# Threshold corrections of two neighbouring units in one chain on GpSimd, and the first count one step after the guess

### What is the reference?

```python
draft = jnp.einsum('bhqd,bhkd->bhqk', qr, kr)
draft = draft + jnp.where(causal_future, neg, 0.0)
num_remain = max(min(Sq, 128), Sq - int(Sq * 0.9))          # 128
_, draft_indices = jax.lax.top_k(draft, num_remain)
mask = full(neg); mask = mask.at[b, h, s, draft_indices].set(0.0)
scores = jnp.einsum('bhqd,bhkd->bhqk', qr, kr) / np.sqrt(HD) + mask
attn = jax.nn.softmax(scores, axis=-1)
out = jnp.einsum('bhqk,bhkd->bhqd', attn, v)
```

### What was edited?

Guess, exponentials, statistics and scores move one step earlier, so that the first count (still 6 ahead) comes a step after the guess (now 7 ahead). The four corrections of a step, each for its own unit, become two: one for the two neighbouring units whose fourth and third counts were just made, one for those whose second and first counts were just made. A correction works on 128x8 numbers instead of 128x4, or on 128x4 where one of the two units has `qt == 0`. The first correction now takes the same ten operations as the others; the guess gains a memset that zeroes its old error.

```diff
-    AHEAD = 7
+    AHEAD = 8
...
-            def move(c):
+            def correct(step_unit, units, moved):
+                first, n = units[0] % SLOTS, len(units)
+                settle = chain()
+                new, old = (error[:, (step_unit + x) % 2, first:first + n, :] for x in range(2))
+                excess, turn, sq, move, rate, level = (
+                    x[:, first:first + n, :] for x in (surplus, turn_back, square, by, slope, thr))
+                settle(t.tensor_tensor(new, count[:, first:first + n, :], excess, ALU.subtract))
+                t.tensor_tensor(turn, new, old, ALU.mult)
+                settle(t.tensor_tensor(sq, new, new, ALU.mult))
+                t.tensor_scalar(turn, turn, 0.0, 0.5, ALU.is_ge, ALU.max)
+                settle(t.tensor_scalar(sq, sq, 4 * WITHIN * WITHIN, None, ALU.is_gt))
+                t.tensor_tensor(rate, rate, turn, ALU.mult)
+                settle(t.tensor_tensor(move, new, sq, ALU.mult))
+                settle(t.tensor_tensor(move, move, rate, ALU.mult))
+                settle(t.tensor_scalar(move, move, -0.5, 1.0, ALU.max, ALU.add))
+                t.tensor_tensor(level, level, move, ALU.mult).then_inc(moved, 1)
+
+            def move(c, moved):
                 def stage(ii, u):
-                    wait_apart(pool, counted[c], k + 1, pool_passed)
-                    ... (ten operations for c > 0, four for c == 0)
+                    units = [v for v in (u, u + 1) if v % TT]
+                    for v in units:
+                        wait_apart(pool, counted[c - (v - u)], searched(ii, v) + 1, pool_passed)
+                    correct(u + c, units, moved)
                 return stage

             def step(has):
-                has(first_guess, 6)
-                has(move(3), 3)
-                has(move(2), 4)
-                has(move(1), 5)
-                has(move(0), 6)
+                has(first_guess, 7)
+                has(move(3, moved_near), 3)
+                has(move(1, moved_far), 5)
...
                     if c == 0:
-                        act.wait_ge(exped, after(ii * UNITS + u + 1))
+                        act.wait_ge(guessed, searched(ii, u) + 1)
+                        act.wait_ge(exped, after(n + 1))
+                    elif c == 3:
+                        act.wait_ge(moved_near, n)
+                    else:
+                        act.wait_ge(moved_far, n + c - 1)
...
-                has(exponentials, 6)
+                has(exponentials, 7)
...
-                dve.wait_ge(moved[4], searched(ii, u) + 1)
+                dve.wait_ge(moved_near, ii * UNITS + u + 1)
...
-                has(statistics, 7)
+                has(statistics, 8)
...
-                has(scores, 7)
+                has(scores, 8)
```

More of the change, by code:

```diff
@@ L523, in attend_layer0 @@
         slope = m.sbuf("slope", [P, SLOTS, R0])
-        count = m.sbuf("count", [P, SLOTS, 5, R0])
-        error = m.sbuf("error", [P, SLOTS, 2, R0])
-        tmp = m.sbuf("tmp", [P, SLOTS, 5, 4, R0])
+        count = m.sbuf("count", [P, SLOTS, R0])
+        exact = m.sbuf("exact", [P, R0])
+        surplus = m.sbuf("surplus", [P, SLOTS, R0])
+        error = m.sbuf("error", [P, 2, SLOTS, R0])
+        tmp = m.sbuf("tmp", [P, SLOTS, 4, R0])
+        turn_back = m.sbuf("turn_back", [P, SLOTS, R0])
+        square = m.sbuf("square", [P, SLOTS, R0])
+        by = m.sbuf("by", [P, SLOTS, R0])
         missing = m.sbuf("missing", [P, R0])
@@ L547, in attend_layer0 @@
         exped = m.sem("exped")
-        moved = m.sems("moved", 5)
+        guessed = m.sem("guessed")
+        moved_near = m.sem("moved_near")
+        moved_far = m.sem("moved_far")
         counted = m.sems("counted", 4)
@@ L619, in _ @@
             start_ahead(pe, *attended)
-            pe.wait_ge(consts_ready, 6)
+            pe.wait_ge(consts_ready, 6 + SLOTS)
             def scores(ii, u):
@@ L711, in below @@
                 wait_apart(dve, exped, after(n + 1), passed)
-                dve.wait_ge(moved[4], searched(ii, u) + 1)
+                dve.wait_ge(moved_near, ii * UNITS + u + 1)
                 for j in range(R0):
                     last = nc.vector.tensor_scalar(junk[:, j, 0:L], exps[slot][:, j, 0:L], thr[:, slot, j:j + 1], None,
-                                                   ALU.is_ge, ALU.add, accum_out=count[:, slot, 4, j:j + 1])
+                                                   ALU.is_ge, ALU.add, accum_out=exact[:, j:j + 1])
                 last.then_inc(step_done, 1)
@@ L729, in select @@
                 dve.wait_ge(step_done, 2)
-                nc.vector.tensor_scalar(missing[:], count[:, slot, 4, :], -1.0, float(KEEP), ALU.mult, ALU.add)\
+                nc.vector.tensor_scalar(missing[:], exact[:], -1.0, float(KEEP), ALU.mult, ALU.add)\
                     .then_inc(step_done, 1)
@@ L796, in step @@
                 has(select, 2)
-                has(statistics, 7)
-            dve.wait_ge(consts_ready, 6)
+                has(statistics, 8)
+            dve.wait_ge(consts_ready, 6 + SLOTS)
             turns(dve, step)
@@ L811, in _ @@
             t.memset(euler[:], math.e).then_inc(consts_ready, 1)
+            for slot in range(SLOTS):
+                t.memset(surplus[:, slot, :], (slot % TT + 1) * P - 2 * TARGET).then_inc(consts_ready, 1)
             def chain():
@@ L832, in first_guess @@
                 settle = chain()
-                var, dev, shift, sd = (tmp[:, slot, 0, x, :] for x in range(4))
+                var, dev, shift, sd = (tmp[:, slot, x, :] for x in range(4))
+                t.memset(error[:, (u + 1) % 2, slot, :], 0.0)
                 t.tensor_tensor(dev, st[:, :, 1], st[:, :, 4], ALU.subtract)
@@ L846, in first_guess @@
                 settle(t.tensor_tensor(sd, sd, shift, ALU.add))
-                t.tensor_tensor(thr[:, slot, :], euler[:], sd, ALU.pow).then_inc(moved[0], 1)
-            def move(c):
-                def stage(ii, u):
[L853 to L857, removed]
-                    wait_apart(pool, counted[c], k + 1, pool_passed)
[L859 to L876, removed]
@@ new lines, in first_guess @@
+                t.tensor_tensor(thr[:, slot, :], euler[:], sd, ALU.pow).then_inc(guessed, 1)
+            def correct(step_unit, units, moved):
[14 more added lines that the diff above has]
+                t.tensor_tensor(level, level, move, ALU.mult).then_inc(moved, 1)
@@ L904, in stage @@
                 def stage(ii, u):
-                    slot, qt = u % SLOTS, u % TT
+                    slot, qt, n = u % SLOTS, u % TT, ii * UNITS + u
                     if qt == 0:
@@ L908, in stage @@
                     L = (qt + 1) * P
-                    act.wait_ge(moved[c], searched(ii, u) + 1)
                     if c == 0:
-                        act.wait_ge(exped, after(ii * UNITS + u + 1))
+                        act.wait_ge(guessed, searched(ii, u) + 1)
[4 more added lines that the diff above has]
+                        act.wait_ge(moved_far, n + c - 1)
                     for j in range(R0):
@@ L914, in stage @@
                                                     bias=thr[:, slot, j:j + 1], scale=-1.0,
-                                                    accum_out=count[:, slot, c, j:j + 1])
+                                                    accum_out=count[:, slot, j:j + 1])
                     last.then_inc(counted[c], 1)
@@ L1866, in constants @@
         density = math.exp(-z * z / 2) / math.sqrt(2 * math.pi)
-        guess[row % P, row // P] = z / 2, 0.5 / ((row + 1) * density)
+        guess[row % P, row // P] = z / 2, -0.25 / ((row + 1) * density)
     iota8 = np.broadcast_to(np.arange(TOP, dtype=np.float32), (P, R0, TOP)).copy()
```

### What does the profiler show before the change?

The page is one execution under the profiler, slowest core; times in us unless marked ns, Lnnn a source line. Parts: engine busy times, 40 slices in busy tenths (PEclk is TensorE's granted clock), DMA queues, the critical chain, the costliest instruction groups (busy, mean ns, idle before and its releaser), DMA issues. The chain is left out here.

```text
span 3982.9 us, 51920 instructions
## 1 busy us (share of the span) xinstructions
PE 3105.5 (78%) x14297; PEld 2406.0 (60%) x14329; DVE 2097.6 (53%) x5097; ACT 1866.9 (47%) x4928; POOL 1442.3 (36%) x4637
## 2 busy tenths in 40 slices
PE   7646664566666664666689999899999999999977
PEld 5435554555555553555444444588888888888843
DVE  3367777777777777777751111234344443434345
ACT  3488886788888885887020010232222323223211
POOL 1277776677777775776010000011010110101000
PEclk9855555555555555555599999999999999999978
DMA  6500000000000000000210000000000000000000
GB/s 174 162 20 17 17 15 11 17 17 17 17 17 16 10 17 16 17 9 1 87 53 0 0 0 0 32 16 27 11 16 26 11 16 26 11 16 11 0 28 26
DMA packets 84987, 99.59 MB, mean 25 GB/s; under 512 B 4932, under 2 KB 62664, under 8 KB 82144
## 3 DMA queue, kind: packets, MB, share of 16 engines
q1 hardware_dynamic: 84708, 97.11, 7.7%
HBM read 67.73 MB, written 29.36 MB: 24 GB/s over the span
## 5 line engine op out<-in xcount | busy, mean ns | idle before, releaser
L913 ACT ACTIVATE a_junk_act<-a_exps,a_thr 128x256 bf16<-128x256 f32 (+2 forms) x1536 | 923.5, 614 | 147.3 <-POOL a_thr L847 145.2
L667 PEld LDWEIGHTS a_ps_o<-v_all,a_pT 128*128 128x128 f32 x2560 | 575.7, 333 | 21.6 <-issue 17.8
L667 PE MATMUL a_ps_o<-v_all,a_pT 128*128 (+1 forms) x2560 | 570.2, 367 | 16.0 <-ACT a_pT L926 16.0
L1531 POOL TENSOR_TENSOR a_probs<-a_probs,a_rinv 128x1024 f32<-128x1024 f32 x64 | 121.4, 1897 | 1117.4 <-DVE a_rinv L1557 1117.4
L631 PE MATMUL a_ps_s<-a_kT,a_qT 64*128 64x384 f32 (+3 forms) x512 | 118.9, 562 | 503.7 <-ACT a_exps L899 489.9
L631 PEld LDWEIGHTS a_ps_s<-a_kT,a_qT 64*128 64x128 f32 x512 | 64.3, 309 | 553.9 <-ACT a_exps L899 532.2
L714 DVE TENSOR_SCALAR_CACHE_REDUCE a_junk<-a_exps,a_thr 128x384 uint8<-128x384 f32 (+2 forms) x384 | 211.9, 607 | 257.6 <-POOL a_thr L876 257.6
L1354 PE MATMUL a_ps_p<-a_xT_high,a_w_low 128*128 128x512 f32 (+1 forms) x768 | 316.8, 412 | 6.9 <-DVE a_w_low L1542 6.9
L651 PE MATMUL a_ps_t<-ident_sb,a_probs 128*128 128x128 f32 x1152 | 293.4, 428 | 28.0 <-DVEq L791 28.0
L899 ACT ACTIVATE a_exps<-a_ps_s,a_nmax 128x384 f32<-128x384 f32 (+3 forms) x512 | 234.9, 523 | 164.2 <-DVE a_stats L702 93.9
L913 ACT ACTIVATION_READ_ACCUMULATOR a_junk_act<-a_exps,a_thr 128x1 f32 x1536 | 307.4, 200 | 0.0
(11 more groups left out here) (216 smaller groups left out, 6568.8 us busy)
## 6 DMA issues: line engine op xcount, KB each, us to landing
qT_scratch<-p_turned SPq DMA_DIRECT2D x32, 512.0 KB, 3.5
a_qT<-qT_scratch SPq DMA_DIRECT2D x64, 256.0 KB, 2.7
a_loaded<-in_w1T SPq DMA_DIRECT2D x8, 1536.0 KB, 6.3
kT_scratch<-p_turned SPq DMA_DIRECT2D x16, 512.0 KB, 4.7
a_kT<-kT_scratch SPq DMA_DIRECT2D x32, 256.0 KB, 3.5
a_loaded<-in_wo1T SPq DMA_DIRECT2D x8, 1024.0 KB, 4.7
xT_all<-in_qw_gu SPq DMA_DIRECT2D x4, 1376.0 KB, 5.8
p_xT<-in_xT SPq DMA_DIRECT2D x16, 256.0 KB, 2.6
```

Of the source, the lines that this page charges most:

```text
L667: last = nc.tensor.matmul(ps_o[:, j * HD0:(j + 1) * HD0], pT[:, bank, j * P:(j + 1) * P], v_all[:, i, kb, :], start=(kb == 0 and j == 0), ...
L913: last = nc.scalar.activation(junk_act[:, c, j, 0:L], exps[slot][:, j, 0:L], ACT.Sign, bias=thr[:, slot, j:j + 1], scale=-1.0, accum_out=c ...
```

### How fast was the old version?

| what | before |
|---|---|
| time, median of 3 runs | 3977.92 us |
| time of the profiled execution | 3984.76 us |
| its span | 3982.9 us |
| TensorE matmul busy | 3105.5 us (78%) |
| VectorE busy | 2097.6 us (53%) |
| ScalarE busy | 1866.9 us (47%) |
| GpSimd busy | 1442.3 us (36%), 4637 instructions |

### What was expected?

The prediction took GpSimd to bound the first attention: 9 to 10 us saved per turn, 16 times, about 150 us, less some 10 us for filling the pipeline, gave 3838 us, range 3780 to 3925 us.

### Faster or slower?

New time over old: 1.0016, so close to no change.

The kernel after the change takes 3983.20 us (median of 20 runs, 3981.86 to 3987.57) against 3976.99 us (20 runs, 3973.01 to 3983.36): ratio 1.0016, 95% interval 1.0009 to 1.0023. It is 0.16% slower, where 3838 us was forecast. The profiled execution took 3985.49 us, with a span of 3983.7 us.

What follows compares the result with a forecast made beforehand.

Steps and rivals of the forecast that it cites:

- That GpSimd bounds the first attention: First attention: GpSimd, busy 386.84 of 500 us, has work for 93% of the time, counting pauses in its dependent chains.
- the forecast's 34 us: GpSimd, first attention: waits put down to others, about 34 us (20.1 + 13.4) in 500 us.
- The forecast's turn of 104 us: First attention: a turn's length before the change, taken as (1847.4 - 189.3)/16 = 104 us.
- The new load of GpSimd: GpSimd, per turn: 282 instructions, about 96 us, become 244, about 83 us, or 85 since cheap ones go.
- That a chain 8 wide costs as one 4 wide: GpSimd's corrections: the width of 8 instead of 4 was taken as free.
- The step that failed: First attention: two engines at about 85 us were expected to give turns of 94 to 95 us, 9 to 10 us saved.
- allowance for unevenness: Per turn: uneven steps and a near correction waiting for the third count make it 94 to 95 us rather than 85.
- The wait of ScalarE for the guess: ScalarE, first attention: this wait, 145.2 us in all, should nearly go, the guess being made a step ahead.
- The near correction's wait for the second count of its pair: VectorE's exact count starts about 2.4 us later a step; 1.5 us more per turn, about 4010 us; chance of slower 0.08.
- The filling: Start of the pipeline: one more step of filling costs some 10 us.

### Why was the prediction wrong?

The forecast was 3838 us, a gain of 3.5%, and the kernel became 0.16% slower. The cause of the outcome: the change took load off GpSimd, but the length of a turn (8 units, about 103 us) is set by a ring, a chain of releases through all four engines that comes back to its start, and GpSimd's load is only part of it. In 515 us GpSimd now waits 107.0 us for counts where it had waited 19.3 us, and the turn went only from 102.9 to 102.1 us. The longer filling of the pipeline ate the rest.

- **That GpSimd bounds the first attention** was right in part. Before the change it waited on others for only 20.1 of 500 us (the other 13.4 of the forecast's 34 us is idle time for which the profile shows no releaser). With 1.1 us cut from each of its six guesses, 6.6 us in all, the turn fell by 3.5 us before the change and by 1.1 us after it. But putting the third count ahead of a copy on ScalarE, which takes nothing off GpSimd, gave 3.0 us a turn before the change. So GpSimd's queue was one long part of the ring, and not a floor under the turn. (The forecast's turn of 104 us spreads the two long turns over all; the median is 102.9.)
- **The new load of GpSimd**, forecast as 83 to 85 us a turn, was right or high. Its waits in the 500 us after are 108.6 + 3.1 us, so it works for (500 - 111.7)/500 x 102.1 = 79 us. That a chain 8 wide costs as one 4 wide held: undisturbed chains take 2.6 us at either width.
- **The step that failed** was the next: with the busiest engines at about 85 us a turn, to set the turn at 94 to 95 us by an allowance for unevenness. How long the turn is once the fullest engine has room isn't told by the engines' sums; it is told by the ring. After the change that was 102.1 us long, 0.8 us below the old turn. Its members can be read in the trace before: an exact count is released by a correction, VectorE's step ends in statistics, these release the exponentials, and these TensorE's scores and turned blocks, which the counts stand behind. VectorE waited 257.6 us and ScalarE 164.2 us at two points of it. Walked back in the trace after, a turn of it holds about 30 us of GpSimd, 29 of VectorE, 26 of ScalarE and 17 of TensorE, and GpSimd's part includes a guess in each half turn that stands ahead of the correction VectorE waits for.
- **The wait of ScalarE for the guess**, 145.2 us, was forecast to nearly go, and did. It was worth nothing by itself. With guess, exponentials, statistics and scores made a step earlier and the corrections left apart, the turn was 103.2 us, for the time came back as waits of the exponentials for the statistics. ScalarE's waits in the first attention were 390.1 us before and 393.4 us after the whole change. A wait that goes is no gain where the ring is as long without it.
- **The near correction's wait for the second count of its pair** (the near correction is the last one, for which VectorE's exact count waits) was named as the strongest way to a slower kernel, at 4010 us. The mechanism was there: for the first unit of each half turn the exact count starts 7.2 instead of 2.9 us after its fourth count. Its size was not what the forecast gave, because the third unit gained (from 7.8 to 4.2 and from 8.9 to 6.8 us), and GpSimd did not stay as full as before. A near correction made alone, with as many instructions, gave nothing (102.3 us a turn), since the other corrections and the guess then stand ahead of the next one. With shorter guesses it gave 1.3 us (101.0 to 99.8).
- **How much ScalarE's order weighs** is shown by a swap of two of its stages. With the third count ahead of the copy of a turned block, so that the fourth and the third count of a step follow each other without a wait for TensorE between them, the turn after the change fell to 96.7 us and the kernel to 3902.96 us, 2.0% below the kernel before. The same swap in the kernel before gave 3.0 us a turn and 3945.13 us. The whole change is thus worth 3.2 us a turn (99.9 against 96.7) once ScalarE's order lets it through, and 0.8 us while it doesn't.
- **The filling**, forecast at 10 us for the step more, measured 9.9 us by luck: the corrections in pairs without the earlier step already start the first exact count 4.7 us later than before, and the earlier step adds 5.2 us. The turns and the end gave back 9.1 us in the two traces. Pairs alone have the same turn as the whole change (102.05 us) and time at 0.9999 of the kernel before, so the step more is most of the 0.16%.

Two things stay open. No run cut the ring link by link, so how the 102.1 us divide among its members is read from traces alone. And some 5 us of the difference of the medians do not show in the two traces. The Trainium skill, in "Perfetto Trace Analysis", section "Identifying the Most-Contended Engine", takes the engine of highest occupancy as the one to optimize first; its section "Optimization Strategy" then looks for what blocks that engine in its gaps. The trace agrees in part. By occupancy ScalarE led VectorE and GpSimd in both kernels (81%), and the swap that closes its gaps for TensorE was worth 3.0 and 5.4 us a turn. But GpSimd's 80 us of pauses between dependent operations don't count as occupancy (77% before the change), and less work there was worth 3.5 us.

### What carries over to other kernels?

Before you take load off the fullest engine of a pipeline that runs over several engines, follow the releases round until they come back to where they began, with each engine's queue in its order, and add up that ring: its length is what the turn can fall to. Here it was 1% below the old turn while GpSimd, ScalarE and VectorE each had work for under 85 us of 102. Merging two short dependent chains halved their cost here (2.6 us for one of either width), but the merged one starts at the later of the two inputs; look which of its outputs somebody waits for first. And on an engine that works in order, look first for a stage that waits on others and stands ahead of one that others wait for: exchanging the two here cost 8 us of new waits in 515 for the output stage and saved 2.2% of the kernel, where the change itself saved nothing.

### What did the runs show of the hardware?

- On GpSimd an elementwise operation of 128x8 f32 takes as long as one of 128x4: 0.20 us each for two tensors, 0.24 to 0.27 us for one and constants (undisturbed, in the timelines after).
- The same operations stretch while VectorE runs certain work. Three of them took 0.66, 0.59 and 0.71 us from 1208.3 to 1210.3 us, while VectorE ran its scalar_tensor_tensor of 128x512 (0.75 us each), and the next ones 0.20 to 0.27 us from 1210.4 us on, under a reduction that reads PSUM. The correction chain at that place took 3.95 us instead of 2.6. The Trainium skill, "SBUF — State Buffer", section "Who interferes with whom", has the two engines share one pair of ports under an exclusive lock. The stretched durations, each close to one VectorE instruction, agree with that, though no run here took one of the two away.
- ScalarE idles some 2.5 us once a turn with nothing that the profile shows (12.3 us, 5 times, in 515 us after). It comes where one turn of the loop ends and the next begins; what it is, no run here shows. GpSimd had the same in the kernel before (13.8 us, 5 times) and no longer showed it after, when it waited for counts anyway.
